# Selection, gather and q/k/v projection of a routed transformer layer in two halves of 16 sequences

## The chip, the cores and the metric

The kernel runs on one core of a Trainium2 chip. The metric is device time in microseconds (us) of one execution; runs are given by their median.

## What is computed

32 sequences of 64 tokens, 512 features, pass through two layers. The first is attention over each sequence and a feed-forward network whose weights come from a table of 16 values. The second layer, which the change touches, is this (from the reference, shortened):

```python
h = einsum('btd,od->bto', x, W) + low-rank term of each sequence's adapter
# routed transformer block on h, k = 8 tokens of every 64
scores = einsum('btd,d->bt', h, w_router)
_, idx = top_k(scores, k); idx = sort(idx)
sel = h[b, idx]                      # 32 * 8 = 256 rows
x = sel.reshape(256, 512); pos = idx.reshape(256)
n = rms_norm(x, ln1_w)
q = (n @ wq + bq).reshape(256, 16, 128)
kk = (n @ wk + bk).reshape(256, 8, 128)
v = (n @ wv + bv).reshape(256, 8, 128)
q, kk = rope(q, pos), rope(kk, pos)
attn_out = causal_attention_over_the_256_rows(q, kk, v) @ wo
x1 = x + attn_out
processed = x1 + silu(rms_norm(x1, ln2_w) @ w_gate) * (... @ w_up) @ w_down
gate = sigmoid(sel_scores)
output = h with rows idx set to gate * processed + (1 - gate) * x
result = x_in + output
```

## The kernel before

Each engine has its own instruction list, written out by hand in order; semaphores tie the lists together. SP issues the loads and stores, POOL (GpSimd) the indirect DMAs, PE (TensorE) the matmuls and transposes, ACT (ScalarE) copies out of PSUM and the exponentials, DVE (VectorE) the rest. An engine that waits holds up everything behind it in its list.

The stretch around the change has these stages.

*Linear tiles* (PE `linear_chunk`, ACT and DVE `linear_tiles`). Sixteen tiles m = 0 to 15 of 128 tokens (two sequences), in four chunks of four. For each, PE transposes x1 (L790), multiplies by W in three passes (L796) and adds the adapter term (L803); ACT copies the result to `h_tile` (L1167); DVE takes its product with the router vector into column m of `score` (L1574) and adds the residual into `out_tile` (L1579); SP stores both (L507, L509). Ahead of each chunk PE makes the adapter product (L778) and DVE masks and splits it (L1560, L1566).

*Selection*, after all sixteen. PE transposes `score` to 16 rows of 128 (two sequences a row). DVE finds the eight greatest of each 64 and ranks them by position in nine small steps (L1595 to L1607). PE transposes the ranks (L817), DVE turns them into one-hot columns `pick` (L1611), and two matmuls with `rope_sb` (L821) give for each of the 256 selected rows its cosines, sines and position; DVE copies `tables` and makes `rowidx` (L1616).

*Gather.* POOL issues four indirect DMAs: `hsel` in two halves of 128 rows (L559), `outsel` in two halves (L563). PE transposes hsel (L829) into banks 4 and 5, ACT copies the columns to `hT` (L1181), DVE makes the inverse norms and the gate's scores.

*q, k, v.* Sixteen tiles of 128 rows by 512 outputs, m = 2 * column block + half: four blocks for q, two for k, two for v, each in four matmuls (L858), in banks m % 4. After tile m PE transposes the rotated tile m - 2 (`turn_tile`, L848). DVE reads each tile with bias, applies the rotation (L1659 to L1674), or writes v (L1677); ACT copies turned tiles to `qT2`, `kT2` (L1190).

*Attention over the 256 rows.* `scores2(g)` (L875, L877) for groups of two heads, DVE `mask_and_max` (L1686, L1691), ACT `exps2` (L1197), DVE `divide` (L1700), transposes of the probabilities (L887), products with v (L896) and the output projection (L906). The feed-forward part (L943, L955) and the scatter of the rows (L568) end the kernel.

SP's list in this stretch is: half of wq, wk and wv when the first layer is done (L496 to L498); the stores of all sixteen linear tiles; then the other half of wq (L512), as its place in SBUF holds a split of x1 until then; after all stores have landed the bias (L519); after both halves of hsel wo (L521); after q/k/v tile 11 wd (L524); w_gate at the end of q/k/v.

Of the kernel before, what the change touches and what calls it, by code (L numbers as in the profile page):

```python
# [18 lines left out]
F32 = mybir.dt.float32  # L19
# [43 lines left out]
def adaln_ffn_kernel(nc, xT, w0, idx, lut, cond, causal, w1, aT, bmT, tokens_adapter, adapter_of_row, scalings,  # L63
# [3 lines left out]
    with ctx:  # L67
# [138 lines left out]
        tables = at("tables", AI + 10240, [NSB, TABW], F32)  # L206
        pick = at("pick", AB + 32768, [NPAIR, 2 * TOPK], F32)
        scratch = at("scratch", AB + 33792, [D], F32)
# [116 lines left out]
        sel_in = sem("sel_in")  # L325
        outsel_in = sem("outsel_in")
# [4 lines left out]
        bias_in = sem("bias_in")  # L331
# [96 lines left out]

        @block.sync
        def _(sp):  # L430
# [110 lines left out]
        def _(pool):  # L541
# [10 lines left out]
            pool.wait_ge(rows_ready, 1)  # L552
            for i in range(2):
                pool.wait_ge(h_stored[i], 16 * NPAIR // 2)
                pool.wait_ge(out_stored[i], 16 * NPAIR // 2)
            pool.wait_ge(h_done, NPAIR)
            pool.wait_ge(xn_done, NPAIR)
            for sb in range(NSB):
                nc.gpsimd.indirect_dma_start(out=hsel[:, sb, :], out_offset=None, in_=h_dram[:, :],  # L559
                                             in_offset=bass.IndirectOffsetOnAxis(ap=rowidx[:, sb:sb + 1], axis=0)  # L560
                                             ).then_inc(sel_in, 16)
            for sb in range(NSB):
                nc.gpsimd.indirect_dma_start(out=outsel[:, sb, :], out_offset=None, in_=out[:, :],  # L563
                                             in_offset=bass.IndirectOffsetOnAxis(ap=rowidx[:, sb:sb + 1], axis=0)
                                             ).then_inc(outsel_in, 16)
# [8 lines left out]
        def _(pe):  # L574
# [194 lines left out]

            def linear_chunk(c):  # L770
# [13 lines left out]
                for t in range(NT):  # L784
# [20 lines left out]
                    mm.then_inc(h_done, 1)  # L805

# [6 lines left out]

            pe.wait_ge(scored, NPAIR)
            nc.tensor.transpose(PS[0:NPAIR, 5, 0:P], score[:, :], ident[:, :]).then_inc(top_pe, 1)
            pe.wait_ge(top, 9)
            nc.tensor.transpose(PS[:, 6, 0:NPAIR], rank[0:NPAIR, :], ident[0:NPAIR, 0:NPAIR]).then_inc(top_pe, 1)  # L817
            pe.wait_ge(top, 11)
            pe.wait_ge(late_in, 32)
            for sb in range(NSB):  # L820
                mm = nc.tensor.matmul(PS[:, 7, sb * TABW:(sb + 1) * TABW],  # L821
                                      pick[:, 8 * sb:8 * sb + 8, :].rearrange("p a b -> p (a b)"), rope_sb[:, :],
                                      start=True, stop=True, skip_group_check=True)
            mm.then_inc(top_pe, 1)
# [9 lines left out]
            pe.wait_ge(out_added, NPAIR)  # L834
            pe.wait_ge(sel_in, 16 * NSB)
            rows_to_columns(hsel, 4)
            pe.wait_ge(ht_copied, KD)
            pe.wait_ge(qkv_in, 64)
            tiles = [(w, n) for w, n in ((wq_sb, 4), (wk_sb, 2), (wv_sb, 2))]
            m = 0  # L840

            def turn_tile(m):

                pe.wait_ge(roped, m + 1)
                if m >= 2:
                    pe.wait_ge(rt_copied, m - 1)
                for h in range(4):
                    mm = nc.tensor.transpose(PS[:, 6 + m % 2, h * P:(h + 1) * P], turned_of(m)[:, h * P:(h + 1) * P],  # L848
                                             ident[:, :])
                mm.then_inc(rt_done, 1)  # L850

            for w, count in tiles:
                for nt in range(count):
                    for sb in range(NSB):
                        if m >= 4:
                            pe.wait_ge(qkv_read, m - 3)
                        for k in range(KD):
                            mm = nc.tensor.matmul(PS[:, m % 4, :], hT[:, k, sb * P:(sb + 1) * P],  # L858
                                                  w[:, k, nt * 512:(nt + 1) * 512], start=(k == 0), stop=(k == KD - 1))
                        mm.then_inc(qkv_done, 1)  # L860
                        if 2 <= m < 14:
                            turn_tile(m - 2)
                        m += 1


            pe.wait_ge(rt_copied, 12)
            pe.wait_ge(qkv_read, 16)

            def scores2(g):

                if g >= 2:
                    pe.wait_ge(s2_masked, g - 1)
                for j in range(HG):
# [36 lines left out]

            NG2 = NHQ // HG
            scores2(0)
            scores2(1)
# [16 lines left out]
            pe.wait_ge(ht_copied, 2 * KD)  # L930
# [43 lines left out]
        def _(act):  # L974
# [178 lines left out]
            def linear_tiles(c):  # L1153
# [6 lines left out]
                for t in range(NT):  # L1160
# [6 lines left out]
                    nc.scalar.copy(h_tile[:, t % 2, :], PS[:, t % 2, :]).then_inc(h_copied, 1)  # L1167

# [4 lines left out]
            def root_of(n):  # L1173

                act.wait_ge(norm, 8 * n + 3)
                nc.scalar.activation(stat[:, 1, :], stat[:, 0, :], ACT.Sqrt).then_inc(root, 1)

            def copy_columns(dst, n):
                act.wait_ge(ht_done, n + 1)
                for k in range(KD):  # L1180
                    nc.scalar.activation(dst[:, k, :], PS[:, 4 + k // 2, (k % 2) * SEL:(k % 2 + 1) * SEL], ACT.Copy,  # L1181
                                         scale=ln_sb[:, n, k:k + 1]).then_inc(ht_copied, 1)

            root_of(0)
            copy_columns(hT, 0)
            for m in range(12):
                act.wait_ge(rt_done, m + 1)
                head, sb = 4 * (m // 2), m % 2
                dst = qT2[:, head:head + 4, sb * P:(sb + 1) * P] if m < 8 else kT2[:, head - 16:head - 12, sb * P:(sb + 1) * P]
                nc.scalar.copy(dst, PS[:, 6 + m % 2, :].rearrange("p (h q) -> p h q", h=4)).then_inc(rt_copied, 1)  # L1190
# [34 lines left out]
            act.wait_ge(gate_seq, 1)  # L1225
# [19 lines left out]
            root_of(1)  # L1245
            copy_columns(h2s[0], 1)
# [28 lines left out]
        def _(dve):  # L1275
# [278 lines left out]
            def linear_tiles(c):  # L1554
# [14 lines left out]
                for t in range(NT):  # L1569
# [12 lines left out]
            for c in range(NCF):  # L1582
                linear_tiles(c)
# [9 lines left out]
            R16 = slice(0, NPAIR)  # L1593
            dve.wait_ge(top_pe, 1)
            step(nc.vector.tensor_copy(scoreT[R16, :], PS[R16, 5, 0:P]))  # L1595
            for j in range(2):
                half = slice(j * S, (j + 1) * S)
                step(nc.vector.max(best[R16, j, :], scoreT[R16, half]))
                step(nc.vector.match_replace(replaced[R16, half], best[R16, j, :], scoreT[R16, half], -3.0e38))
            step(nc.vector.tensor_tensor(picked[R16, :], replaced[R16, :], scoreT[R16, :], ALU.not_equal))  # L1600
            dve.wait_ge(zeroed, 3)
            for j in range(2):
                half = slice(j * S, (j + 1) * S)
                step(nc.vector.tensor_tensor_scan(rank[R16, half], onesr[R16, :], picked[R16, half], 0.0,
                                                  ALU.mult, ALU.add))

            step(nc.vector.tensor_tensor(rank[R16, :], rank[R16, :], picked[R16, :], ALU.mult))  # L1607
            assert tops[0] == 9
            dve.wait_ge(top_pe, 2)
            step(nc.vector.tensor_copy(rankT[:, :], PS[:, 6, 0:NPAIR]))  # L1610
            step(nc.vector.tensor_tensor(pick[:, :, :], rankT[:, :].unsqueeze(2).to_broadcast([P, NPAIR, 2 * TOPK]),  # L1611
                                         slots_sb[:, :].unsqueeze(1).to_broadcast([P, NPAIR, 2 * TOPK]), ALU.is_equal))
            assert tops[0] == 11
            dve.wait_ge(top_pe, 3)
            step(nc.vector.tensor_copy(tables[:, :, :].rearrange("p a b -> p (a b)"), PS[:, 7, 0:NSB * TABW]))
            nc.vector.tensor_tensor(rowidx[:, :], tables[:, :, TABW - 1], pair_sb[:, :], ALU.add).then_inc(rows_ready, 1)  # L1616

            def inverse_rms(src, n):

                seen = [8 * n]  # L1620
# [256 lines left out]
```

## Time and profile before

| | |
|---|---|
| median of 3 runs | 955.1 us (951.97 to 955.92) |
| profiled execution | 957.43 us, its span 955.6 us |
| PE busy | 869.1 us, 91% |
| DVE busy | 677.4 us, 71% |
| ACT busy | 357.9 us, 37% |
| mean granted clock of PE | 0.966 of full |

The span runs from the first to the last instruction of one execution. The chain of waits is followed back from the last instruction, at each step to what released it. Idle time of an engine off that chain costs nothing.

### The profile page before, as it was taken

To read this page: it belongs to the slowest core of one execution; us is meant where nothing else is said; L and a number is where in the kernel's file an instruction comes from. 1 tells how busy PE (TensorE), PEld (TensorE's weight loads), DVE (VectorE), ACT (ScalarE), POOL (GpSimd) and SP (SyncE) were. 2 spreads that over 40 slices of the span, in tenths; PEclk is the share of its full clock that TensorE was granted. 3 is DMA by queue.
4 is the path that set the end of the run, shared out by engine and by line. 5 is a ranking of instruction groups with operands and counts; after the bars stand their busy time and mean duration, and the time that the engine had idled before them with its cause. 6 is when DMAs were issued, how large, how long until landed. Compare 5 with 4: busy or idle time off the path is not lost.

```text
span 955.6 us, 13458 instructions
## 1 busy us (share of the span) xinstructions
PE 869.1 (91%) x5382; PEld 728.4 (76%) x5382; DVE 677.4 (71%) x814; ACT 357.9 (37%) x673; POOL 12.4 (1%) x15
## 2 busy tenths in 40 slices
PE   2979999997979999999979999999995799896997
PEld 2869989897867887888868888888784444685996
DVE  5788989989828997888876886444443574775764
ACT  5456676575443212122121212222221110674553
POOL 1100000000000000000000000000001000000000
PEclk9999999999979999999999999999997799897999
DMA  7002012020516001010010101006426504521000
GB/s 272 23 1 79 23 62 62 24 78 2 171 45 237 33 0 33 1 34 16 16 34 1 51 0 56 1 0 253 169 106 253 231 1 163 233 89 45 1 0 22
DMA packets 23760, 69.77 MB, mean 73 GB/s; under 512 B 2848, under 2 KB 11424, under 8 KB 21152
## 3 DMA queue, kind: packets, MB, share of 16 engines
q1 hardware_dynamic: 23232, 67.52, 19.3%
q0 software_dynamic: 480, 1.57, 0.4%
q8 instruction: 34, 0.56, 0.2%
q14 instruction: 14, 0.11, 0.0%
HBM read 55.98 MB, written 13.11 MB: 72 GB/s over the span
## 4 chain that ended last, share of the span: by engine, by line
PE 78%; DVE 12%; ACT 4%; issue 3%; DMA 3%; POOL 0%; SPq 0%; DVEq 0%; ACTq 0%
PE PS L730 24%; PE PS L748 11%; PE PS L858 6%; PE PS L582 6%; PE PS L943 5%; PE PS L611 4%; PE PS L796 4%; PE PS L668 3%; PE PS L955 2%; PE PS L906 2%; PE PS L634 2%; PE PS L625 2%; PE PS L651 1%; DMA h_dram<-h_tile 1%; DVE rowsum L1421 1%
## 5 line engine op out<-in xcount | busy, mean ns | idle before, releaser
L730 PE MATMUL PS<-ys,wtabA 128*128 (+1 forms) x576 | 136.9, 394 | 7.0 <-DVE wtabA L1361 5.1
L730 PEld LDWEIGHTS PS<-ys,wtabA 128*128 128x128 f32 x576 | 109.5, 191 | 30.9 <-issue 7.1
L582 PE MATMUL PS<-xs,w_sb 128*128 128x256 f32 x768 | 98.2, 291 | 24.2 <-DVE xs L1373 17.3
L582 PEld LDWEIGHTS PS<-xs,w_sb 128*128 128x128 f32 x768 | 96.7, 200 | 25.6 <-issue 25.6
L1107 ACT ACTIVATE sg<-PS 128x512 f32<-128x512 f32 x44 | 26.3, 599 | 213.4 <-PE PS L730 213.4
L730 PE MATMUL PS<-ys,wtabB 128*128 (+1 forms) x384 | 89.7, 389 | 0.0
L730 PEld LDWEIGHTS PS<-ys,wtabB 128*128 128x128 f32 x384 | 72.1, 188 | 15.0
L1486 DVE TENSOR_TENSOR hf<-sg,PS 128x512 f32<-128x512 f32 x44 | 30.2, 685 | 64.2 <-ACT sg L1107 36.1
L748 PE MATMUL PS<-hs,wtabA 128*128 128x512 f32 x288 | 69.2, 389 | 0.0
L748 PEld LDWEIGHTS PS<-hs,wtabA 128*128 128x128 f32 x288 | 54.1, 188 | 11.2
L1278 DVE TENSOR_SCALAR spare<-bit,lut_diff,lut_sb 128x1536 int32<-128x1536 int32 x55 | 58.4, 1081 | 0.0
L1005 ACT COPY kbd<-PS 32x256 f32<-32x256 f32 x128 | 46.6, 364 | 27.6 <-PE PS L582 26.1
L668 PE MATMUL PS<-oT,w_sb 128*128 128x256 f32 x384 | 51.3, 297 | 2.9 <-issue 2.9
L943 PEld LDWEIGHTS PS<-h2s,gus 128*128 128x128 f32 x384 | 50.4, 201 | 4.2 <-issue 3.0
L943 PE MATMUL PS<-h2s,gus 128*128 128x256 f32 x384 | 50.9, 292 | 2.7 <-issue 2.7
L668 PEld LDWEIGHTS PS<-oT,w_sb 128*128 128x128 f32 x384 | 50.6, 207 | 3.4 <-issue 3.3
L1475 DVE TENSOR_TENSOR x<-PS,x 128x2048 f32<-128x2048 f32 x16 | 36.7, 2292 | 22.3 <-PE PS L748 22.3
L1113 ACT CAST hs<-hf 128x512 fp32r<-128x512 f32 x44 | 27.3, 621 | 64.4 <-DVE hf L1486 41.0
L796 PE MATMUL PS<-w_sb,x1s 128*128 128x512 f32 x192 | 48.0, 398 | 0.0
L748 PE MATMUL PS<-hs,wtabB 128*128 128x512 f32 (+1 forms) x192 | 46.3, 390 | 0.2 <-DVE hs L1496 0.2
L611 PE MATMUL PS<-w_sb,xs 128*128 128x512 f32 x192 | 45.7, 393 | 0.8 <-ACT qT L1011 0.8
L1040 ACT COPY probT<-PS 64x512 f32<-64x512 f32 x64 | 37.2, 582 | 15.5 <-PE PS L634 14.7
(204 smaller groups left out, 1427.4 us busy)
## 6 DMA issues: line engine op xcount, KB each, us to landing
idx_raw<-in_idx SPq DMA_DIRECT2D x22, 384.0 KB, 3.2
w_raw<-in_w SPq DMA_DIRECT2D x5, 1024.0 KB, 7.1
xr<-in_xT SPq DMA_DIRECT2D x8, 512.0 KB, 4.0
y_dram<-yc SPq DMA_DIRECT2D x8, 512.0 KB, 3.6
y_raw<-y_dram SPq DMA_DIRECT2D x4, 1024.0 KB, 7.6
x<-in_xT SPq DMA_DIRECT2D x1, 4096.0 KB, 15.8
wq_sb<-in_wq SPq DMA_DIRECT2D x2, 2048.0 KB, 7.5
h_dram<-h_tile SPq DMA_DIRECT2D x16, 256.0 KB, 2.0
```

The costliest lines, as they stand in the source:

```text
L582: mm = nc.tensor.matmul(out, w_sb[w][a][:, k, e * P:(e + 1) * P], xs[b][:, k, :], start=(n == 0), stop=(n == 3 * KD - 1))
L611: mm = nc.tensor.matmul(PS[:, v_bank(c) + t, :], xs[a][:, k, t * P:(t + 1) * P], w_sb[2][b][:, k, :], start=(n == 0), stop=(n == 3 * KD - 1))
L668: mm = nc.tensor.matmul(out, w_sb[3][a][:, k, e * P:(e + 1) * P], oT[b][:, k, :], start=(n == 0), stop=(n == 3 * KD - 1))
L730: mm = nc.tensor.matmul(PS[:, 4 + 2 * p + q, :], w[a][:, q * D + k * P:q * D + (k + 1) * P], ys[b][:, k, bass.ds(c * CF, CF)], start=(n == ...
L748: mm = nc.tensor.matmul(PS[:, d, :], w[a][0:rows, 2 * D + d * P:2 * D + (d + 1) * P], hs[b][0:rows, p, :], start=(f == 0 and n == 0), stop ...
L796: nc.tensor.matmul(PS[:, t % 2, :], x1s[a][c % 2][:, k, t * P:(t + 1) * P], w1_sb[b][:, k, :], start=(n == 0), stop=False)
L858: mm = nc.tensor.matmul(PS[:, m % 4, :], hT[:, k, sb * P:(sb + 1) * P], w[:, k, nt * 512:(nt + 1) * 512], start=(k == 0), stop=(k == KD - 1))
L943: mm = nc.tensor.matmul(PS[:, 4 + u, q * SEL:(q + 1) * SEL], gus[a][:, u, q * KD + k, :], h2s[b][:, k, :], start=(n == 0), stop=(n == 3 * ...
L1005: ins = nc.scalar.copy(kbd[32 * h:32 * h + 32, e, :, (h % 2) * S:(h % 2 + 1) * S], src)
L1040: ins = nc.scalar.copy(dst[:, :, h, :], src[:, :, j, :])
L1278: return nc.vector.tensor_scalar(dst.bitcast(I32), bit3[:, :], lut_diff[:, j:j + 1], lut_sb[:, j:j + 1].bitcast(I32), ALU.bitwise_and, ALU ...
L1475: nc.vector.tensor_tensor(part, PS[:, 0:KD, :], part, ALU.add).then_inc(acc_added, 1)
```

## The change

Pairs of sequences 0 to 7 are half 0, pairs 8 to 15 half 1; each half gives 128 selected rows.

- The selection of half 0 is put among the linear tiles: transposing the scores after tile 8, the ranks after tile 10, the table matmul after tile 11, the transposes of hsel[0] after tile 14 (PE); ranking, picking, row index, squares and inverse norm after tiles 8, 10, 11, 13 and 14 (DVE); columns and root after tile 14 (ACT).
- The gather of half 0 waits for the first eight tiles' stores and reads only that part of h_dram.
- The q/k/v tiles are reordered: eight tiles of half 0 (q0 to q3, k0, k1, v0, v1), then eight of half 1 (q0, k0, q1, q2, q3, k1, v0, v1), banks (m + 2) % 4 and 4, 5 for the last two.
- The selection of half 1 is put behind tiles 0, 1, 2 and 6.
- The first two groups of scores2 come after tiles 13 and 14.
- The bias is loaded in two DMAs of half the columns; wo waits for hsel[1], wd for tile 13.

```diff
+        QKV = [("q", 0, 0), ("q", 1, 0), ("q", 2, 0), ("q", 3, 0), ("k", 0, 0), ("k", 1, 0), ("v", 0, 0), ("v", 1, 0),
+               ("q", 0, 1), ("k", 0, 1), ("q", 1, 1), ("q", 2, 1), ("q", 3, 1), ("k", 1, 1), ("v", 0, 1), ("v", 1, 1)]
+        def qkv_bank(m):
+            return (m + 2) % 4 if m < 14 else 4 + m - 14
...
@@ block.sync
-            sp.dma_start(bias_sb[:, :], bias).then_inc(bias_in, 16)
-            sp.wait_ge(sel_in, 16 * NSB)
+            for n in range(2):
+                cols = slice(n * NHQ * HD, (n + 1) * NHQ * HD)
+                sp.dma_start(bias_sb[:, cols], bias[:, cols]).then_inc(bias_in[n], 16)
+            for sb in range(NSB):
+                sp.wait_ge(sel_in[sb], 16)
             sp.dma_start(wo_sb[:, :, :], wo).then_inc(wo_in, 16)
             WD_EARLY = NF1 - 4
-            sp.wait_ge(qkv_done, 12)
+            sp.wait_ge(qkv_done, 14)
...
@@ block.gpsimd
-            pool.wait_ge(rows_ready, 1)
+            for sb in range(NSB):
+                pool.wait_ge(rows_ready, sb + 1)
+                for i in range(2):
+                    pool.wait_ge(h_stored[i], 16 * HPAIR // 2 * (sb + 1))
+                nc.gpsimd.indirect_dma_start(out=hsel[:, sb, :], out_offset=None, in_=h_dram[0:TOK // NSB * (sb + 1), :],
+                                             in_offset=bass.IndirectOffsetOnAxis(ap=rowidx[:, sb:sb + 1], axis=0)
+                                             ).then_inc(sel_in[sb], 16)
...
@@ block.tensor, linear_chunk
                     mm.then_inc(h_done, 1)
+                    if m == 8:
+                        transpose_scores(0)
+                    elif m == 10:
+                        transpose_ranks(0)
+                    elif m == 11:
+                        pick_tables(0)
+                    elif m == 14:
+                        transpose_selected(0)
...
+            def qkv_tile(m):
+                kind, nt, sb = QKV[m]
+                w = {"q": wq_sb, "k": wk_sb, "v": wv_sb}[kind]
+                if m >= 14:
+                    pe.wait_ge(ht_copied, 2 * KD)
+                elif m >= 4:
+                    pe.wait_ge(qkv_read, m - 3)
+                elif m >= 2:
+                    pe.wait_ge(h_copied, NPAIR - 3 + m)
+                else:
+                    pe.wait_ge(out_added, NPAIR - 1 + m)
+                for k in range(KD):
+                    mm = nc.tensor.matmul(PS[:, qkv_bank(m), :], hT[:, k, sb * P:(sb + 1) * P],
+                                          w[:, k, nt * 512:(nt + 1) * 512], start=(k == 0), stop=(k == KD - 1))
+                mm.then_inc(qkv_done, 1)
...
+            pe.wait_ge(ht_copied, KD)
+            pe.wait_ge(qkv_in, 64)
+            for m in range(len(QKV)):
+                if m == 8:
+                    pe.wait_ge(ht_copied, 2 * KD)
+                qkv_tile(m)
+                if m == 0:
+                    transpose_scores(1)
+                elif m == 1:
+                    transpose_ranks(1)
+                elif m == 2:
+                    pick_tables(1)
+                elif m == 6:
+                    transpose_selected(1)
+                if m - 2 in ROPED:
+                    turn_tile(ROPED.index(m - 2))
+                if m == 13:
+                    pe.wait_ge(rt_copied, 8)
+                    scores2(0)
+                elif m == 14:
+                    scores2(1)
+            pe.wait_ge(rt_copied, 12)
+            pe.wait_ge(qkv_read, 16)
...
@@ block.scalar
+            for r in range(len(ROPED)):
+                if r == 4:
+                    copy_selected(1)
+                copy_turned(r)
+                if r == 4:
+                    root_selected(1)
...
@@ block.vector, linear_tiles
+                    if m == 8:
+                        rank_scores(0)
+                    elif m == 10:
+                        pick_ranks(0)
+                    elif m == 11:
+                        rows_of_picks(0)
+                    elif m == 13:
+                        square_selected(0)
+                    elif m == 14:
+                        invert_selected(0)
...
+            rank_scores(1)
+            pick_ranks(1)
+            dve.wait_ge(bias_in[0], 16)
+            with_rope(0)
+            rows_of_picks(1)
+            for r in range(1, 4):
+                with_rope(r)
+            dve.wait_ge(bias_in[1], 16)
+            with_rope(4)
+            square_selected(1)
+            with_rope(5)
+            invert_selected(1)
+            with_bias(6)
+            with_bias(7)
+            for r in range(6, 12):
+                with_rope(r)
             dve.wait_ge(late_in, 32)
             mask_and_max(0)
+            with_bias(14)
             mask_and_max(1)
+            with_bias(15)
             divide(0)
```

`rank_scores`, `pick_ranks` and `rows_of_picks` hold the former selection steps on 8 rows instead of 16; `square_selected` and `invert_selected` the former inverse norm and gate scores for one half; `with_rope` and `with_bias` the former body of the loop over the q/k/v tiles.

## Rows read from the trace of the kernel before

**Rows 1.** The page: busy time and share of each engine, instructions.

```profile
PE 869.1 (91%) x5382; PEld 728.4 (76%) x5382; DVE 677.4 (71%) x814; ACT 357.9 (37%) x673; POOL 12.4 (1%) x15
```

**Rows 2.** Chain of waits, 723 to 748 us: start, length, what.

```profile
723.57 0.44 PE PS L790 x4
...
726.75 0.69 PE PS L803 x3
...
727.46 0.59 ACT h_tile L1167
...
728.78 0.60 DVE out_tile L1579
...
731.66 0.29 DVE rank L1607
...
733.07 1.67 PE PS L821 x4
...
735.88 1.12 POOL hsel L559
...
737.31 6.32 DMA hsel<-h_dram,rowidx
743.76 1.96 PE PS L829 x8
...
747.36 12.09 PE PS L858 x24
```

**Rows 3.** Instructions of SP in order of time: start, length of the issue.

```profile
729.95 0.35 SPq L512 DMA_DIRECT2D wq_sb<-in_wq  x1
731.67 0.34 SPq L519 DMA_DIRECT2D bias_sb<-in_bias  x1
```

**Rows 4.** DMA issues, 725 to 812 us: size, us to landing.

```profile
wq_sb<-in_wq SPq DMA_DIRECT2D x1, 2048.0 KB, 7.4
bias_sb<-in_bias SPq DMA_DIRECT2D x1, 2048.0 KB, 11.1
```

**Rows 5.** DVE in order of time: end of linear tiles 11 and 13.

```profile
710.48 0.69 DVE L1579 TENSOR_TENSOR out_tile<-h_tile,PS 128x512 f32<-128x512 f32 x1
...
720.95 0.68 DVE L1579 TENSOR_TENSOR out_tile<-h_tile,PS 128x512 f32<-128x512 f32 x1
```

**Rows 6.** Stretches: length, PE, PEld, DVE, ACT, POOL busy; clock, DMA share, GB/s.

```profile
729.00:731.00 2.00, 0.11 (x1) 0.00 (x0) 1.83 (x9) 0.35 (x1) 0.00 (x0) 0.75 0.78 279
...
749.00:751.00 2.00, 2.00 (x4) 0.86 (x3) 0.00 (x0) 0.00 (x0) 0.00 (x0) 0.63 0.83 360
...
770.00:800.00 30.00, 30.00 (x95) 14.90 (x94) 21.07 (x37) 4.69 (x8) 0.00 (x0) 1.00 0.17 66
...
814.00:816.00 2.00, 0.55 (x3) 0.14 (x2) 1.84 (x3) 1.95 (x4) 0.00 (x0) 1.00 1.10 459
...
818.00:820.00 2.00, 0.82 (x4) 0.45 (x5) 1.97 (x4) 1.43 (x6) 0.00 (x0) 0.68 0.97 418
...
824.00:826.00 2.00, 2.00 (x10) 1.67 (x9) 1.28 (x2) 1.26 (x5) 0.00 (x0) 0.61 0.35 57
```

**Rows 7.** Chain of waits: one turned tile and one q/k/v tile.

```profile
759.45 0.44 PE PS L848 x4
759.89 3.44 PE PS L858 x8
```

**Rows 8.** Chain of waits, 809 to 819 us.

```profile
809.39 0.76 DVE v L1677
...
814.04 1.28 ACT L1197
815.33 1.87 ACT prob L1197 x8
...
817.44 1.04 DVE prob L1700 x2
818.52 0.77 PE PS L887 x3
```

More of the change, by code:

```diff
@@ L324, in adaln_ffn_kernel @@
         rows_ready = sem("rows_ready")
-        sel_in = sem("sel_in")
-        outsel_in = sem("outsel_in")
+        sel_in = [sem(f"sel_in{sb}") for sb in range(NSB)]
+        outsel_in = [sem(f"outsel_in{sb}") for sb in range(NSB)]
+        norm_sel = sem("norm_sel")
+        root_sel = sem("root_sel")
         qkv_in = sem("qkv_in")
@@ L330, in adaln_ffn_kernel @@
         wd_late_in = sem("wd_late_in")
-        bias_in = sem("bias_in")
+        bias_in = [sem(f"bias_in{n}") for n in range(2)]
         wg_in = sem("wg_in")
@@ L767, in _, with transpose_scores, transpose_ranks, pick_tables @@
             down(*before)
+            def transpose_scores(half):
+                pe.wait_ge(scored, HPAIR * (half + 1))
+                nc.tensor.transpose(PS[0:HPAIR, SCORE_BANK, 0:P], score[:, HPAIR * half:HPAIR * (half + 1)],
+                                    ident[:, :]).then_inc(top_pe, 1)
+            def transpose_ranks(half):
+                bank, at_col = RANK_AT[half]
+                pe.wait_ge(top, NTOP * half + 9)
+                nc.tensor.transpose(PS[:, bank, at_col:at_col + HPAIR], rank[0:HPAIR, :],
+                                    ident[0:HPAIR, 0:HPAIR]).then_inc(top_pe, 1)
+            def pick_tables(half):
+                bank, at_col = TABLE_AT[half]
+                pe.wait_ge(top, NTOP * half + 11)
+                pe.wait_ge(late_in, 32)
+                nc.tensor.matmul(PS[:, bank, at_col:at_col + TABW],
+                                 pick[:, HPAIR * half:HPAIR * (half + 1), :].rearrange("p a b -> p (a b)"), rope_sb[:, :],
+                                 start=True, stop=True, skip_group_check=True).then_inc(top_pe, 1)
+            def transpose_selected(half):
+                pe.wait_ge(sel_in[half], 16)
+                for k in range(KD):
+                    mm = nc.tensor.transpose(PS[:, SCORE_BANK, k * P:(k + 1) * P], hsel[:, half, k * P:(k + 1) * P],
+                                             ident[:, :])
+                mm.then_inc(ht_done, 1)
             def linear_chunk(c):
@@ L811, in _ @@
                 linear_chunk(c)
[L814 to L824, printed above, removed]
             def rows_to_columns(src, bank):
@@ L831, in rows_to_columns, with turn_tile @@
                 mm.then_inc(ht_done, 1)
[L834 to L846, printed above, removed]
+            def turn_tile(r):
+                pe.wait_ge(roped, r + 1)
+                if r >= 2:
+                    pe.wait_ge(rt_copied, r - 1)
@@ L847, in turn_tile @@
                 for h in range(4):
-                    mm = nc.tensor.transpose(PS[:, 6 + m % 2, h * P:(h + 1) * P], turned_of(m)[:, h * P:(h + 1) * P],
+                    mm = nc.tensor.transpose(PS[:, 6 + r % 2, h * P:(h + 1) * P], turned_of(r)[:, h * P:(h + 1) * P],
                                              ident[:, :])
                 mm.then_inc(rt_done, 1)
[L852 to L863, printed above, removed]
@@ L1167, in linear_tiles, with root_selected, copy_selected @@
                     nc.scalar.copy(h_tile[:, t % 2, :], PS[:, t % 2, :]).then_inc(h_copied, 1)
+                    if m == 14:
+                        copy_selected(0)
+                        root_selected(0)
+            def root_selected(sb):
+                act.wait_ge(norm_sel, NSTAT * sb + 2)
+                nc.scalar.activation(stat[:, 1, sb:sb + 1], stat[:, 0, sb:sb + 1], ACT.Sqrt).then_inc(root_sel, 1)
+            def copy_selected(sb):
+                act.wait_ge(ht_done, sb + 1)
+                for k in range(KD):
+                    nc.scalar.activation(hT[:, k, sb * P:(sb + 1) * P], PS[:, SCORE_BANK, k * P:(k + 1) * P], ACT.Copy,
+                                         scale=ln_sb[:, 0, k:k + 1]).then_inc(ht_copied, 1)
             act.wait_ge(d_done, group_step[-1])
@@ L1171, in _, with root_of_result, copy_result, copy_turned @@
                 linear_tiles(c)
-            def root_of(n):
-                act.wait_ge(norm, 8 * n + 3)
+            def root_of_result():
+                act.wait_ge(norm, 3)
                 nc.scalar.activation(stat[:, 1, :], stat[:, 0, :], ACT.Sqrt).then_inc(root, 1)
-            def copy_columns(dst, n):
-                act.wait_ge(ht_done, n + 1)
+            def copy_result():
+                act.wait_ge(ht_done, NSB + 1)
                 for k in range(KD):
[L1181 to L1190, printed above, removed]
+                    nc.scalar.activation(h2s[0][:, k, :], PS[:, 4 + k // 2, (k % 2) * SEL:(k % 2 + 1) * SEL], ACT.Copy,
+                                         scale=ln_sb[:, 1, k:k + 1]).then_inc(ht_copied, 1)
+            def copy_turned(r):
+                kind, nt, sb = QKV[ROPED[r]]
+                act.wait_ge(rt_done, r + 1)
+                dst = (qT2 if kind == "q" else kT2)[:, 4 * nt:4 * nt + 4, sb * P:(sb + 1) * P]
+                nc.scalar.copy(dst, PS[:, 6 + r % 2, :].rearrange("p (h q) -> p h q", h=4)).then_inc(rt_copied, 1)
+            for r in range(len(ROPED)):
[4 more added lines that the diff above has]
+                    root_selected(1)
             def exps2(g):
@@ L1591, in step @@
                 dve.wait_ge(top, tops[0])
[L1593 to L1616, printed above, removed]
@@ new lines, in pick_ranks @@
+            def pick_ranks(half):
+                pairs = slice(HPAIR * half, HPAIR * (half + 1))
+                bank, at_col = RANK_AT[half]
+                dve.wait_ge(top_pe, 3 * half + 2)
+                step(nc.vector.tensor_copy(rankT[:, pairs], PS[:, bank, at_col:at_col + HPAIR]))
+                step(nc.vector.tensor_tensor(pick[:, pairs, :], rankT[:, pairs].unsqueeze(2).to_broadcast([P, HPAIR, 2 * TOPK]),
+                                             slots_sb[:, :].unsqueeze(1).to_broadcast([P, HPAIR, 2 * TOPK]), ALU.is_equal))
+                assert tops[0] == NTOP * half + 11
@@ new lines, in rows_of_picks, with sel_step @@
+            def rows_of_picks(half):
+                bank, at_col = TABLE_AT[half]
+                dve.wait_ge(top_pe, 3 * half + 3)
+                step(nc.vector.tensor_copy(tables[:, half, :], PS[:, bank, at_col:at_col + TABW]))
+                nc.vector.tensor_tensor(rowidx[:, half:half + 1], tables[:, half, TABW - 1:TABW], pair_sb[:, half:half + 1],
+                                        ALU.add).then_inc(rows_ready, 1)
+            sel_steps = [0]
+            def sel_step(ins):
+                ins.then_inc(norm_sel, 1)
+                sel_steps[0] += 1
+                dve.wait_ge(norm_sel, sel_steps[0])
@@ L1622, in step, with inverse_rms @@
+            for c in range(NCF):
+                linear_tiles(c)
+            def inverse_rms(src):
+                seen = [0]
                 def step(ins):
@@ new lines, in with_rope @@
+                cos = tables[:, sb, 0:ROPE_W].unsqueeze(1).to_broadcast([P, 8, ROPE_W])
+                nc.vector.tensor_tensor(times_cos[:, :].rearrange("p (a w) -> p a w", a=8),
+                                        biased[:, 0, :].rearrange("p (a w) -> p a w", a=8), cos,
+                                        ALU.mult).then_inc(rope_seq, 1)
+                y4 = times_sin[:, :].rearrange("p (h a w) -> p h a w", h=4, a=2)
+                for a in range(2):
+                    sin = tables[:, sb, (1 + a) * ROPE_W:(2 + a) * ROPE_W].unsqueeze(1).to_broadcast([P, 4, ROPE_W])
+                    nc.vector.tensor_tensor(y4[:, :, a, :], x4[:, :, 1 - a, :], sin, ALU.mult).then_inc(rope_seq, 1)
@@ L1786, in _ @@
                 block_of_inner(u, u, first=True)
-            dve.wait_ge(outsel_in, 16 * NSB)
+            for sb in range(NSB):
+                dve.wait_ge(outsel_in[sb], 16)
             dve.wait_ge(gate_seq, 8)
```

149 lines of the change are left out of this document (82 added, 67 removed).

## The prediction

> **What bounds the kernel now.** The page comes first: TensorE is busy for 91% of the span [rows 1]. A gain must therefore be an idle stretch of PE that closes, and the chain of waits says where one lies. From 727.44 us (last L803 piece: 726.75 plus 0.69) to 747.36 us (first L858 piece) the chain leaves PE almost wholly [rows 2]. The last linear tile is copied by ACT, scored and added by DVE, ranked (the last of the nine steps ends at 731.95), turned into one-hot rows and tables, and then both halves of hsel are gathered: issued from 735.88 on, landed at 737.31 plus 6.32, 743.63 us. Its transposes start at 743.76 [rows 2], and with the copies of the columns they fill the rest. That is 19.9 us in which PE does some 4 us of small work.
>
> The third view, SP's queue, shows what is behind this gap. The second half of wq is issued only at 729.95 us [rows 3], since it stands in SP's order behind the store of the last out_tile, and it takes 7.4 us to land [rows 4], until 737.35. Today the gather hides it. If the gather goes, this transfer becomes the last to arrive.
>
> **The change part by part.** All is summed against the profiled execution, 957.43 us (span 955.6); it lies 2.3 us above the median of 955.1, and I carry the difference over.
>
> *Extra work among the linear tiles.* PE gets one transpose of the scores, one of the ranks, one table matmul and four transposes of hsel. Transposes cost 0.11 us each (four L790 in 0.44) [rows 2]. Two tables took 1.67 us at the low clock [rows 2], so one is some 0.4 at the high one. Sum 0.11 + 0.11 + 0.4 + 0.44 = 1.1 us; nothing hides it, since PE has no idle time here.
> DVE and ACT have room. The first ranking (2.6 us, from the end of out_tile at 729.38 to 731.95 [rows 2]) runs after tile 8 and its result is asked for after tile 10, so tile 9 covers it, with two tiles' time of 3.87 us each (723.57 to 727.44). The gather hsel[0] is ready to issue about 712.0 us: DVE ends tile 11 at 711.2 [rows 5], plus 0.2 us of PE's delay, plus some 0.6 us for table and row index. From rowidx to landing took under 7.75 us (two issues, the second landing at 743.63, minus 735.88) [rows 2], which gives 719.7. DVE asks for it when tile 13 is done, 721.6 [rows 5] plus 0.6, so 2.5 us later; PE asks after tile 14, at 723.57 plus 0.6, 4.5 us later. In the queues behind these waits stand tile 14 on DVE and tile 15 on PE. DVE's invert_selected(0) ends about when the last h_tile is copied. Cost of these waits: nothing, while the gather is no more than 4.5 us slower.
>
> *The gap.* PE ends the linear tiles at 728.5. out_tile, SP's store and the wq issue all move by 1.1 us: issue at 731.05, landed at 738.45. Tile 0 of qkv waits for it (ht_copied is long there; out_added 15 too), so qkv starts at 738.5 where it was 747.36: 8.8 us gained. SP's order ahead of wq is unchanged. The bias is issued 1.7 us after wq [rows 3], and its 2 MB landed 11.1 us later [rows 4] while gathers ran too. Its first half lands at about 741 here, ahead of the first reader at 749.
>
> *The clock.* A stretch's mean clock tells where in it the level of 2.4 GHz gave way to 1.2: a mean of 0.75 is half of the stretch at each. So it fell at 730.0 us, 2.6 us into the gap, and was back at 750.5 [rows 6], after 3.1 us of qkv matmuls, which had the transposes of hsel from 743.76 on before them. At 818.5 us PE restarts with no such prelude, and the clock is low from 818.7 to 825.6, 6.9 us [rows 6]. After the change PE idles for 10 us, still long against 2.6, and nothing precedes tile 0. I take 6.5 us at half speed, which lies near the restart without prelude: a loss of 3.2 us, against 1.6 before. Bounds: 0 if the clock does not fall, 3.5 if it is low for 6.9 us.
>
> *The qkv stage.* A tile is 3.44 us and a turn 0.44 [rows 7]. Sixteen tiles make 55.0, eleven turns ahead of the last tile 4.8, the second selection 1.1 as above, and two groups of scores2 placed after tiles 13 and 14 make 2.6 (one matmul of 512 columns is a quarter of 3.44, so 256 columns are 0.43 and 128 are 0.21; two heads a group: 1.3). With the clock's 3.2 that is 66.7 us, so the last tile ends at 738.5 + 66.7 = 805.2, against 809.37, just ahead of v [rows 8].
> Does the second selection stall anything? Tile 0 ends at 745.1 at the latest; ranking 2.7 us, until 747.8, is under tile 1 (ends 748.6); pick and rope of tile 0 until 752.5, the row index at 753.1, the gather until 760.8. PE asks for hsel[1] after tile 6, at 738.5 + 7 x 3.44 + 4 turns of 0.44 + 3.2 + 0.6 = 768.1: 7.3 us to spare. DVE is busy for 21.07 of 30 us in this stage [rows 6], so 2.7 us per tile of 3.87; the ranking it takes in is caught up in two or three tiles, and four PSUM banks of tiles lie between. Behind the gather waits wo's load (SP) of 4 MB, by twice wq's 7.4 us [rows 4] some 15 us long: issued at 760.8, landed at 776, first read after 805. The wd load waits for tile 13 instead of tile 11, some 3 us later relative to the tiles, and is read more than 60 us later.
>
> *The tail of qkv.* Before, from the end of the last tile at 809.37 to the first transpose of probabilities at 818.52 there are 9.15 us: v 0.76, scores, mask, maximum, table load 1.28, exps 1.87, divide 1.04 [rows 8]. Now scores and maxima of two groups are done under tiles 14 and 15, but ACT's exps2(0) stands behind the copy of the last turned tile. What remains is turn 0.6, copy 0.59 (as h_tile) [rows 2], table load 1.28, exps 1.87, divide 1.25: 5.6 us [rows 8]. 805.2 + 5.6 = 810.8, against 818.52.
>
> Everything behind that keeps its order and shifts as a whole. **Sum: 7.7 us gained**, profiled time 949.7; on the median 955.1 - 7.7 = 947.4 us. By the bounds of the clock it is 7.4 to 10.9.
>
> **A rule against it.** Gathers now run beside a busy DVE, where before they ran in its silence. The nearest rows are these: DVE is 70% busy in the qkv stage [rows 6], and among the linear tiles some 35% (the product and out_tile of a tile lie between 728.05 and 729.38 [rows 2], 1.3 us of 3.87). If descriptors were made only while DVE stands still, 7.7 us would grow to 7.7 / 0.30 = 25.7 us for the second gather and to 7.7 / 0.65 = 11.8 for the first. The Trainium skill, page "SBUF — State Buffer", section "Who interferes with whom", says that DVE instructions in a two-port mode lock GpSimd out and starve the descriptors of its DMAs, while tensor_tensor with two SBUF inputs contends only with GpSimd's reads. Most instructions there are of the latter kind, and no row of this kernel shows a gather beside them.
>
> **The rivals.**
> 1. *Clock kept before the softmax* (chance 0.2). PE's idle stretch ahead of the first probability transposes was 4 us (its last work ends at about 814.55), and the clock fell at its end [rows 6]. Now scores2(2) follows the copy of the last turned tile, 806.4 to 807.7, and the stretch is 3.1 us. If the clock stays, the 6.9 us at half speed are worth up to 3.4, and less where the chain runs through DVE and ACT, say 2.5: 947.4 - 2.5 = 944.9. For it speaks the shorter pause, against it that the first fall came 2.6 us into a gap.
> 2. *The gap closes wholly* (0.03). Were wq no limit, the gap would be 1 to 2 us and the time about 938. Against it speaks SP's order; the issue cannot come ahead of the last out_tile.
> 3. *The gathers starve* (0.08), the one that ends on the other side. With 25.7 us for the second, PE waits 25.7 - 7.7 - 7.3 = 10.7 us after tile 6, and the first costs nothing on PE (4.1 us late, 4.5 to spare): 947.4 + 10.7 = 958.1. It decides the sign when PE's waits reach 7.7 us, so with the second gather at 22.7 us; slower by over 0.5% from 12.5 us of waits on. For it: both engines busy; against it: the row index is ready early and the work is small (each issue 1.12 us on POOL [rows 2]).
> 4. *Half of it given back* (0.14). Small stalls that I costed at nothing: DVE's late start in qkv, the wait for the root at tile 6, exps2 and divide behind with_bias(15), or the last out_tile (and so wq) some us later because square and invert stand ahead of it on DVE. 2 to 5 us together: 949 to 952.
> The forecast itself (0.55) has its own range of 945.5 to 949.
>
> **How the numbers follow.** Range: from rival 1 to the better half of rival 4, 943.5 to 950.5; left out are rival 2, rival 3 and the tail of 4, some 0.17. A measurement of this kernel tells about 0.5%, 4.8 us. Faster by more, that is under 950.3: forecast 0.55, rival 1 and 2 0.23, and about half of rival 4, 0.85 in all. Same: the rest of 4 and a third of rival 3, 0.10. Slower 0.05.
>
> **What would show it.** Right: in the changed profile PE idles about 10 us before the first qkv matmul and the releaser is the wq DMA, issued near 731; no wait for hsel on PE; first matmuls at the low clock; ACT's exps about 2 us after the last turn. Wrong: a PE or DVE wait for hsel over 1 us; a later out_tile; a wq landing of clearly more or less than 7.4 us; a clock that stays high, or low for over 7 us.

## The result and the profile after

The changed kernel takes 947.27 us (median of 6 runs, 945.26 to 948.06) against 955.49 us before (6 runs, 951.97 to 956.03). The ratio is 0.9919, with a 95% interval of 0.9898 to 0.9939: 8.2 us gained where 7.7 were forecast. The runs of the two kernels do not overlap.

The chain of waits of the changed kernel, from the end of the linear tiles to the first transposes of probabilities. Its lines have new numbers: L848 is the last part of a linear tile (L803 before), L897 a q/k/v matmul (L858), L881 a turned tile (L848), L1272 exps2 (L1197), L1813 divide (L1700), L921 the transposes of probabilities (L887), L811 the transposes of hsel (L829).

```profile
720.94 0.44 PE PS L811 x4
...
724.58 0.68 PE PS L848 x3
725.25 10.15 issue
735.41 6.19 PE PS L897 x8
...
741.71 3.44 PE PS L897 x8
...
764.74 0.44 PE PS L811 x4
...
798.34 3.43 PE PS L897 x8
801.77 0.45 PE PS L881 x4
...
802.85 1.28 ACT L1272
804.15 1.87 ACT prob L1272 x8
...
806.25 1.04 DVE prob L1813 x2
807.33 0.56 PE PS L921 x3
```

It is to be held against [rows 2, 7, 8]. The gap on PE was 19.9 us and is 10.15. Tile 0 takes 6.19 us, the next 3.44. From the last q/k/v matmul (801.77) to the transposes (807.33) it is 5.56 us where it was 9.15. The chain calls the gap "issue" and names no releaser for it; SP's instructions (start, length) and the DMA issues (us to landing) do:

```profile
727.87 0.35 SPq L528 DMA_DIRECT2D wq_sb<-in_wq  x1
729.59 0.89 SPq L537 DMA_DIRECT2D bias_sb<-in_bias  x2
```

```profile
wq_sb<-in_wq SPq DMA_DIRECT2D x1, 2048.0 KB, 7.4
...
hsel<-h_dram,rowidx POOLq DMA_INDIRECT x2, 3.4
```

727.87 plus 7.4 is 735.3, and PE starts at 735.41. The gathers, median 3.4 us from issue to landing, are about half as long as in [rows 2]. They are issued long before PE asks for them, at 720.94 and 764.74 in the chain above:

```profile
709.05 1.12 POOL L575 DMA_INDIRECT hsel<-h_dram,rowidx  x1 [676.24 <-DMA h_dram<-h_tile]
...
750.18 0.95 POOL L575 DMA_INDIRECT hsel<-h_dram,rowidx  x1 [38.75 <-DVE rowidx L1708]
```

The clock in stretches of the changed kernel (columns as in [rows 6]):

```profile
729.00:731.00 2.00, 0.00 (x0) 0.00 (x0) 0.00 (x0) 0.00 (x0) 0.00 (x0) 0.81 0.84 279
...
739.00:741.00 2.00, 2.00 (x4) 0.82 (x3) 0.00 (x0) 0.00 (x0) 0.00 (x0) 0.63 0.20 82
...
808.00:810.00 2.00, 1.46 (x6) 1.31 (x7) 1.93 (x6) 0.88 (x2) 0.00 (x0) 0.69 0.92 393
...
812.00:814.00 2.00, 2.00 (x14) 1.76 (x13) 1.41 (x3) 1.86 (x9) 0.00 (x0) 0.96 0.90 291
```

By the means it fell at 730.2 us, came back at 740.5, 5.1 us after tile 0 began, fell again at 808.8, after PE had restarted, and came back at 812.2: 3.4 us, where [rows 6] gave 6.9.

The two profiled spans differ by 12.2 us (955.6 and 943.4), more than the medians. 3.1 us of it lie ahead of everything that was changed, as the first matmul of the linear tiles shows, once in each kernel (duration min/median/max, first and last start):

```profile
L778 PE MATMUL PS<-x1s,a_sb x48: 388/389/397, 652.6 to 711.5; 128*128 128x512 f32 x48
```

```profile
L823 PE MATMUL PS<-x1s,a_sb x48: 388/389/525, 649.5 to 708.9; 128*128 128x512 f32 x48
```

Over the profiles of this study this start lies anywhere from 646.7 to 652.6 us, in kernels that are equal up to there. So single spans are not compared below, only medians, and stretches within a span from the end of the linear tiles on. From there the two are: to the first transposes of probabilities 82.1 us against 91.1 (9.0 gained), with 0.9 us more inside the linear tiles, and 136.1 against 137.1 behind them (1.0 gained). Of this last, 1.2 us lie in the softmax part, up to the transposes of the second norm (53.7 us against 54.9), where the low clock is 3.4 us shorter and the order of the work is the same; behind it 0.2 is lost. 9.0 - 0.9 + 1.0 = 9.1, and the 3.1 of the start make the 12.2.

### The profile page after: what moved, and what is told of

Read it like the earlier page. It is cut to its first block, busy times and chain, and to the rows that moved or that the text cites. A ratio compares the mean times of both kernels' runs of the same rounds, so it can differ in the third digit from the quotient of the medians.

```text
span 943.4 us, 13493 instructions
## 1 busy us (share of the span) xinstructions
PE 865.6 (92%) x5384; PEld 724.9 (77%) x5384; DVE 681.3 (72%) x835; ACT 358.4 (38%) x678; POOL 12.1 (1%) x15
## 4 chain that ended last, share of the span: by engine, by line
PE 79%; DVE 11%; issue 4%; ACT 3%; DMA 2%; POOL 0%; SPq 0%; DVEq 0%; ACTq 0%
PE PS L749 24%; PE PS L767 11%; PE PS L897 6%; PE PS L601 5%; PE PS L999 5%; PE PS L630 4%; PE PS L841 4%; PE PS L687 3%; PE PS L1011 2%; PE PS L940 2%; PE PS L653 2%; PE PS L644 2%; PE PS L670 1%; DMA h_dram<-h_tile 1%; DVE rowsum L1496 1%
## 5 line engine op out<-in xcount | busy, mean ns | idle before, releaser
L601 PE MATMUL PS<-xs,w_sb 128*128 128x256 f32 x768 | 95.5, 286 | 22.4 <-DVE xs L1448 16.8
L601 PEld LDWEIGHTS PS<-xs,w_sb 128*128 128x128 f32 x768 | 94.0, 195 | 23.7 <-issue 23.7
```

Source lines behind the costliest of these rows:

```text
L601: mm = nc.tensor.matmul(out, w_sb[w][a][:, k, e * P:(e + 1) * P], xs[b][:, k, :], start=(n == 0), stop=(n == 3 * KD - 1))
```

## The experiments

The early-wq kernel, its twin on the kernel before, and two that undo parts of the change ran on one chip (the kernel before there: 954.15 us); the others on another (955.96 us). Across the two chips, and against the 947.27 us of the changed kernel, the ratios are the fairer comparison; the intervals are 95% intervals.

**Early wq.** The gap is the wait for one load that stands behind all stores in SP's list. Its place in SBUF is free after tile 11.

```diff
-            with sp.Fori(0, NCF) as c:
+            with sp.Fori(0, NCF - 1) as c:
                 (four tiles: store h_tile, store out_tile)
             sp.wait_ge(h_done, NT * (NCF - 1))
             sp.dma_start(wq_sb[:, 0:2, :], wq[:, 0:2, :]).then_inc(qkv_in, 16)
+            (the last four tiles' stores)
```

> The changed kernel, with the other half of wq loaded ahead of the last four stores pairs instead of behind them (its place in SBUF is free once linear tile 11 is done). Theory (the gap of 10.2 us before the first q/k/v tile is the wait for this load alone): the gap closes to under 1 us and the clock does not fall, so tile 0 takes 3.4 us instead of 6.2. The first half of the bias becomes the next limit, landing some 7 us after its issue; DVE waits for it and PE loses about 3 us behind it. Together 10 us less than the changed kernel: about 937.5 us, ratio to the kernel before 0.981. Rival (the gap is set by the last out_tile, the columns of hsel or the clock): the gap stays above 5 us, ratio 0.990 to 0.993.

Measured: 934.81 us, ratio 0.9791 (0.9756 to 0.9827). Stretches of PE around the end of the linear tiles (at 726.93) of this kernel:

```profile
724.00:728.00 4.00, 4.00 (x16) 2.82 (x15) 2.39 (x11) 2.34 (x5) 0.00 (x0) 1.00 0.36 133
728.00:732.00 4.00, 4.00 (x11) 1.72 (x10) 2.30 (x11) 0.00 (x0) 0.00 (x0) 1.00 0.35 131
732.00:736.00 4.00, 4.00 (x11) 1.76 (x10) 1.50 (x6) 0.00 (x0) 0.00 (x0) 1.00 0.97 332
```

PE has no idle time and the clock stays at 1.00. The chain now runs through the bias, and PE (second fence) idles for it ahead of the first turned tile:

```profile
731.15 5.25 DMA bias_sb<-in_bias
736.48 0.76 DVE biased L1774
```

```profile
739.41 0.66 PE L884 MATMUL PS<-ident,turned_b 128*128 128x128 f32 x4 [1.40 <-DVE turned_b L1788]
```

The theory holds, and the rival's 0.990 lies outside the interval. The new limit was met but cost less than foretold, 1.4 us of PE and not 3, and the time is 2.7 us below the forecast. The other side of the edit: the first gather, issued at 710.71, 0.2 us after wq, took 8.1 us, and PE still asked for it later.

**Early wq in the kernel before**, the same edit alone.

> The kernel before with the same early load of wq and nothing else. Theory (selection and gather set its gap of 19.9 us, wq is hidden behind them): the chain ahead of the gather is as long as it was; the gather, which took 6.3 us beside the loads of wq and bias and 3.4 us in the changed kernel with idle queues, gets faster by 2 to 3 us, so the time is about 953 us, ratio 0.997. Rival (the load is what is waited for): 10 us less, ratio 0.99. Rival (the gather's length has nothing to do with the loads): ratio 1.000, the gather still over 6 us.

Measured: 952.31 us, ratio 0.9987 (0.9970 to 1.0004). The chain:

```profile
723.79 0.59 ACT h_tile L1170
...
733.63 3.87 DMA hsel<-h_dram,rowidx
...
741.23 11.98 PE PS L861 x24
```

From the end of the linear tiles (723.77) to the first q/k/v matmul it is 17.5 us instead of 19.9, and all of the 2.4 us is the gather (3.87 instead of 6.32). The time alone does not tell 0.997 from no change. It does exclude that the load was what the kernel before waited for: that would be a ratio of 0.99. The load becomes the limit only once the selection is out of the gap.

**First selection behind the linear tiles.** The halves, the new order and the second selection stay.

```diff
-                    if m == 8:
-                        transpose_scores(0)
...
             for c in range(NCF):
                 linear_chunk(c)
+            transpose_scores(0)
+            transpose_ranks(0)
+            pick_tables(0)
+            transpose_selected(0)
```

(and the same move on ACT and DVE)

> The changed kernel with the selection of half 0 behind the linear tiles instead of among them; the halves, the order of q/k/v and the second selection stay. Theory (what the change gains is that this selection leaves the gap): the gap grows from 10.2 to about 16 us (out_tile 1.9, ranking to row index 5.5, gather 6.5 beside the loads, transposes and columns 2), the linear tiles lose 1.1 us; about 5 us more than the changed kernel, 952 us, ratio 0.997. Rival (the halves and their order bring the gain, wherever the first selection stands): ratio 0.992.

Measured: 952.03 us, ratio 0.9974 (0.9953 to 0.9996), 4.8 us above the changed kernel's median and by the ratios 5.2. The first transpose behind the linear tiles, then the chain of this kernel:

```profile
723.29 0.27 PE L791 MATMUL PS<-ident,score 128*8 128x128 f32 x1
```

```profile
730.90 7.54 DMA hsel<-h_dram,rowidx
...
740.83 6.71 PE PS L893 x8
```

The linear tiles end at 723.3, so the gap is 17.5 us, where 16 were expected; the gather of one half takes 7.54 us here beside the loads of wq and bias. The rival's 0.992 lies outside the interval. Taking this selection out of the gap is most of what the change gains, 5.2 of some 7.8 us by the ratios. The rest, a gain of 0.26% with an interval from 0.04 to 0.47%, is of the size of the 2.4 us by which this gap is still shorter than the 19.9 us before; no run splits it further.

**scores2 behind the tiles again.**

```diff
-                if m == 13:
-                    pe.wait_ge(rt_copied, 8)
-                    scores2(0)
-                elif m == 14:
-                    scores2(1)
             pe.wait_ge(rt_copied, 12)
             pe.wait_ge(qkv_read, 16)
+            scores2(0)
+            scores2(1)
```

(on DVE with_bias(14) and with_bias(15) come first, then the two mask_and_max)

> The changed kernel with the first two groups of scores2 put back behind all q/k/v tiles (and mask_and_max behind with_bias(14) and (15)). Theory: the tail from the last q/k/v matmul to the first transpose of probabilities grows from 5.6 to about 9.2 us while the tiles' stretch loses the 2.6 us of the scores, so 1 us net; the pause of PE ahead of the transposes grows and the low clock lasts longer, another 0 to 1.5 us. About 948.5 to 949.5, ratio 0.993. Rival (the interleaving carries most of the gain): 3.5 us or more, ratio 0.996.

Measured: 945.70 us, ratio 0.9922 (0.9893 to 0.9951), which the times cannot tell from the changed kernel's 0.9919, nor from the 0.993 that was expected; they do exclude the rival's 0.996. In microseconds it is 2.8 below the forecast's lower end, on a chip where the kernel before was faster too. The end of the last q/k/v tile and the first transposes of probabilities in its chain:

```profile
795.80 0.45 PE PS L881 x4
...
805.09 0.56 PE PS L921 x3
```

The tail is 9.3 us, close to the 9.15 of [rows 8], instead of 5.6. The tiles' stretch began at 731.85 and took 63.95 us instead of 66.4, as the four scores are gone from it. Together 73.2 us against 71.9: the interleaving is worth 1.3 us in the profile, near the 1 us expected. The low clock behind it did not last longer: 3.4 us in both kernels.

**The gap kept busy.** 88 transposes whose result nobody reads.

```diff
             pe.wait_ge(ht_copied, KD)
+            for _ in range(88):
+                nc.tensor.transpose(PS[:, SCORE_BANK, 0:P], ident[:, :], ident[:, :])
             pe.wait_ge(qkv_in, 64)
```

> The changed kernel with 88 transposes of the unit matrix (0.11 us each, 9.7 us) on PE in the gap before the wait for wq; their result is read by nobody. Theory (tile 0 took 6.2 us instead of 3.44 only because PE had been idle and its clock was low): the granted clock stays high through the gap, tile 0 takes 3.4 us, the gap's length stays 10.2 us; 2.7 us less than the changed kernel, ratio to the kernel before about 0.988. Rival (tile 0 is slow for another reason, such as the loads that still run): tile 0 stays over 5 us, ratio 0.991.

Measured: 946.68 us, ratio 0.9923 (0.9895 to 0.9951). The 0.988 that was expected lies outside the interval, and no gain over the changed kernel's 0.9919 can be seen. Its chain and its clock:

```profile
722.04 0.70 PE PS L848 x3
...
725.36 7.52 DMA wq_sb<-in_wq
732.92 3.70 PE PS L897 x8
...
802.36 0.92 PE PS L921 x3
```

```profile
728.00:732.00 4.00, 4.00 (x39) 4.00 (x38) 0.00 (x0) 0.00 (x0) 0.00 (x0) 1.00 0.94 401
...
802.00:804.00 2.00, 0.98 (x4) 0.61 (x5) 1.97 (x4) 1.26 (x5) 0.00 (x0) 0.60 0.94 401
...
808.00:810.00 2.00, 2.00 (x10) 1.74 (x9) 1.30 (x3) 1.25 (x6) 0.00 (x0) 0.70 0.28 53
```

The mechanism holds at its place: the clock stays up, tile 0 takes 3.70 us instead of 6.19, and from the end of the linear tiles (722.74) to the transposes it is 79.6 us instead of 82.1. But the low phase after the softmax pause, 802.4 to 809.2, is 6.8 us here, and the rest from the transposes to the end of the span (940.0) takes 137.6 us instead of 136.1. So 1.5 of the 2.5 us is lost again in this profile, 1.2 of it in the softmax part (54.9 us instead of 53.7); the 1 us that is left is too small for the times to show. The low phase behind that pause comes in two lengths. It is 3.4 us in the changed kernel, in those with scores2 or the first selection put back, in the one with wo beside the gather and with early wq and bias. It is 6.8 us here, in the kernel before (6.9 as the prediction reads it), in its early-wq twin and with early wq. What decides it stays open. Each length is from one execution, and executions of one kernel differ as well: 19 of the kernel before on one chip have mean granted clocks from 0.962 to 0.968. So it is not shown that the length belongs to the kernel, nor that keeping the gap busy caused the longer one here.

**Early wq and early bias.**

```diff
-            (wait for all stores of h_tile and out_tile)
             sp.wait_ge(scored, NPAIR)
             for n in range(2):
                 ...
+                if n:
+                    (the same wait)
                 sp.dma_start(bias_sb[:, cols], bias[:, cols]).then_inc(bias_in[n], 16)
```

> The early load of wq, and the first half of the bias issued ahead of the waits for the last stores. Theory: in the early-wq kernel DVE waited 1.8 us for the bias, and the first turned tile held PE for 1.7 us; with the bias issued 1.5 to 2 us sooner both go, so 1.5 us less than the early-wq kernel: about 933.3 us, ratio 0.9775. Rival (two stores and the second half still share the queues, so the bias lands as late): no difference, ratio 0.979.

Measured: 932.88 us, ratio 0.9766 (0.9728 to 0.9805), 1.9 us below early wq, with intervals that overlap, so the times do not tell the theory from the rival's 0.979. In the profile DVE no longer waits for the bias, which settles the mechanism: its two halves landed 5.1 and 6.4 us after their issue.

**wo beside the second gather.** One execution, so its time carries no verdict.

```diff
-            for sb in range(NSB):
-                sp.wait_ge(sel_in[sb], 16)
+            sp.wait_ge(sel_in[0], 16)
+            sp.wait_ge(rows_ready, NSB)
             sp.dma_start(wo_sb[:, :, :], wo).then_inc(wo_in, 16)
```

> The changed kernel with the 4 MB load of wo issued as soon as the second row index is ready, so that it runs beside the second gather instead of after it. Theory (a gather is slow because of the loads beside it, not because of busy engines): hsel[1] takes 6 to 7 us from issue to landing instead of 3.4, and nothing else moves, as PE asks for it 11 us after its landing. Rival (the gathers of the kernel before were slow for another reason): it stays at 3.3 to 3.6 us.

Measured: 944.64 us. The issues of wo and of the second gather, in SP's and POOL's order:

```profile
749.35 0.33 SPq L540 DMA_DIRECT2D wo_sb<-in_wo  x1
```

```profile
749.54 0.94 POOL L575 DMA_INDIRECT hsel<-h_dram,rowidx  x1 [38.91 <-DVE rowidx L1708]
```

The landing times of the two gathers of hsel in this kernel, then in the changed one with its wo behind them:

```profile
DMA to landing us min/median/max: 3.4/7.6/11.8
```

```profile
DMA to landing us min/median/max: 3.3/3.4/3.5
```

The second takes 11.8 us beside the 4 MB load, which landed 13.4 us after its issue. Load traffic lengthens a gather, more than the 6 to 7 us expected, and it still landed 2.8 us before PE asked for it (749.54 + 11.8 = 761.3, against 764.1); DVE waited 0.7 us for it.

**Busy pauses.** The kernel with early wq and bias, with transposes that nobody reads, `keep_busy(26)` ahead of the first transposes of probabilities, `keep_busy(46)` after the output projection and `keep_busy(20)` behind the transposes of the second norm.

> The kernel with early wq and bias, and transposes of the unit matrix on PE, read by nobody, in three pauses: 26 ahead of the first transposes of probabilities, 46 after the output projection, 20 behind the transposes of the second norm. Theory (the clock falls in each pause and costs half of some 3 to 6 us afterwards): the clock stays high, the first heads of the softmax part and the first gate and up blocks run at full speed; 3 to 5 us less than without, about 929 us, ratio 0.973. Rival (there DVE and ACT set the pace, or the extra work delays the real one): within 1 us of the kernel without.

Measured: 928.87 us, ratio 0.9731 (0.9703 to 0.9759), 4.0 us below the kernel without, as the theory has it; the intervals of the two overlap a little. The stretches of that one, then of this one:

```profile
785.00:800.00 15.00, 10.79 (x47) 7.57 (x46) 8.40 (x16) 7.80 (x23) 0.00 (x0) 0.89 0.84 345
...
840.00:860.00 20.00, 11.58 (x60) 10.02 (x59) 12.50 (x33) 9.22 (x21) 0.00 (x0) 0.74 0.15 52
```

```profile
785.00:800.00 15.00, 13.63 (x79) 10.35 (x77) 9.54 (x18) 9.69 (x33) 0.00 (x0) 1.00 0.83 335
...
840.00:860.00 20.00, 18.72 (x149) 17.57 (x148) 15.74 (x39) 10.70 (x23) 0.00 (x0) 1.00 0.09 39
```

The clock stays at 1.00 through both. From the last turned tile to the transposes of probabilities it is 5.57 us in both kernels, so the first filling delayed nothing. From those transposes to the end of the span it is 131.8 us instead of 135.7: 1.2 us less up to the transposes of the second norm, 2.7 behind them. The three pauses were filled together, and no run parts them. This is the fastest version: 27 us below the kernel before, some 18 below the changed one by the ratios.

## Why the prediction was right, point by point

- *The next thing to arrive is wq.* Forecast: issued at 731.05, landed 7.4 us later, gap about 10 us. Measured: landed 7.4 us after its issue, gap 10.15. The issue itself came 2.6 us behind the end of the linear tiles, where the forecast has 2.5; the whole kernel ran some 3 us earlier. Early wq shows it by taking the wait away, its twin shows that it was no limit before.
- *Extra work among the linear tiles*, 1.1 us forecast, 0.9 measured. No wait for hsel on PE: the transposes follow tile 14 at once. The root and inverse steps on DVE ended before the last h_tile, so out_tile was not late.
- *The gather* was mis-sized: 7.7 us from row index to landing, while it is 3.4 from issue to landing. The forecast took the time for two gathers, one behind the other, and the row of a gather that ran beside the loads of wq and bias [rows 2, 3]. It cost nothing, since the term only set how much room was left: 11 us instead of 7.3 for the second (750.18 + 3.4 = 753.6, against 764.74).
- *The clock.* Forecast 6.5 us low after the gap, loss 3.2; measured 5.1 us, tile 0 is 2.75 us longer than the next. The term was 0.5 us too large.
- *The q/k/v stage* 66.7 us forecast, 66.4 measured; the tail 5.6 forecast, 5.56 measured. Up to the transposes of probabilities the profile thus has 9.0 - 0.9 = 8.1 us gained, against 7.7.
- *Rival 1* came half true: the clock did fall at the start of the softmax part, but was low for 3.4 us instead of 6.9, worth 1.0 us. The forecast's sum had "everything behind shifts as a whole" and missed this. That it came out in the changed kernel's profile is luck as far as is known: the early-wq and gap-kept-busy kernels hold the whole change, and there the low phase is 6.8 us.
- *Rival 2*, the gap closing wholly, did not come with this change. The reason given, that the issue cannot come ahead of the last out_tile, holds for SP's list as it stands and not for the kernel: the early-wq run issues the load at 710.53, with four pairs of stores behind it, and the estimate of 938 us stands beside 934.8.
- *Rival 3*, starving gathers: the two gathers beside a busy DVE took 3.3 to 3.5 us. DVE was busy for 1.39 of the 3.45 us of the first and for 3.28 of the 3.42 us of the second, mostly with tensor_tensor and scalar_tensor_tensor, so descriptors were made while it worked. This excludes the rival. The Trainium skill ("SBUF — State Buffer", "Who interferes with whom") has it that two-port instructions starve the descriptors and that tensor_tensor contends only with GpSimd's reads. For tensor_tensor the trace agrees, as these gathers were not slower; no run here puts a long two-port instruction beside a gather. What did lengthen a gather was load traffic, to between 3.9 and 11.8 us.
- *Rival 4*, small stalls: DVE's wait for the root at tile 6 was there, 1.05 us, and held nobody up. The last out_tile was not late, and exps2 and divide did not wait behind with_bias(15).

## What to carry to other kernels

When the chain through a gap is moved away, look for what else lands in that gap: here it was a load hidden behind the stores in one queue's list, and it held back more than half of the possible gain (0.8% without the move, 2.1% with it). Price a DMA by the traffic that will run beside it, not by the row of the old place. Time won from an idle stretch of TensorE is partly a matter of the clock. The low clock behind a later pause may come out longer or shorter, here 6.8 or 3.4 us, for a reason that these runs do not show, so look there too before you credit a gain or a loss to the change.

## What the runs showed of the hardware

- An indirect gather of 128 rows of 2 KB: 3.3 to 3.5 us with idle load queues, 3.9 beside the bias alone, 6.3 to 8.5 beside wq (with and without bias), 11.8 beside the 4 MB load of wo.
- A gather beside a DVE that was busy for 3.28 of 3.42 us with tensor_tensor and scalar_tensor_tensor took no longer than the others, 3.3 to 3.5 us.
- Idle stretches of PE of 10.2, 4.0 and 2.9 us were followed by 5.1, 6.9 and 3.4 us at 1.2 GHz. In the changed kernel a pause of 5.3 us (to 861.02), with a second of 2.7 us behind it, was followed by 9.2 us at 1.2 GHz. Transposes of the unit matrix through the pauses kept 2.4 GHz (granted clock 1.00) and delayed nothing that the profile shows.
